# Two copies of a broadcast operand in DRAM in place of four, loaded by four transfers a token

### What does this kernel compute?

```python
beta_all = jax.nn.sigmoid(proj(W_beta) + b_beta)
def step(S, inp):
    k, v, q, beta = inp
    kn = k / (jnp.linalg.norm(k, axis=-1, keepdims=True) + 1e-06)
    retrieved = jnp.einsum('bhij,bhj->bhi', S, kn)
    delta = v - retrieved
    S = jnp.tanh(beta[..., None] * S + delta[..., None] * kn[..., None, :])
    Sq = jnp.einsum('bhij,bhj->bhi', S, q)
    return (S, Sq * jax.nn.silu(Sq))
```

### What was edited?

The decays are stored in two copies. The load of a token is split by image group into four transfers, each of 32 partitions, and within each the partitions take copy 0 and copy 1 in turn. The wait counts four transfers.

```diff
-COPIES = 4
+COPIES = 2
...
 def load_beta(sp, beta_rows, beta, t, s, beta_in):
 
-    rows = beta_rows[t // STEPS, :, :, t % STEPS].rearrange("n c (a f) -> (n c) a f", a=1)
-    sp.dma_start(beta[s][:], rows.broadcast_to([B4 * COPIES, NCELL // COPIES, B8 * E])).then_inc(beta_in[s], 16)
+
+    for n in range(B4):
+        rows = beta_rows[t // STEPS, n, :, t % STEPS].rearrange("(a c) f -> a c f", a=1)
+        sp.dma_start(beta[s][NCELL * n:NCELL * (n + 1)], rows.broadcast_to([NCELL // COPIES, COPIES, B8 * E])
+                     ).then_inc(beta_in[s], 16)
...
             for t in range(T):
-                pool.wait_ge(beta_in[t % AHEAD], 16 * (t // AHEAD + 1))
+                pool.wait_ge(beta_in[t % AHEAD], 16 * B4 * (t // AHEAD + 1))
```

### What does the profiler show before the change?

One profiled execution on the slowest core, in us unless ns is written; L12 is line 12 of the kernel. 1 busy time (PEld: TensorE's weight loads), 2 busy tenths in 40 slices (PEclk: granted clock), 3 DMA queues, 4 the chain that ended last, 5 costly groups with the idle time before them and its releaser, 6 DMA issues. The chain is left out here.

```text
span 767.8 us, 13857 instructions
## 1 busy us (share of the span) xinstructions
PE 608.4 (79%) x4952; PEld 380.7 (50%) x4953; DVE 350.0 (46%) x703; ACT 300.7 (39%) x642; POOL 355.6 (46%) x334
## 2 busy tenths in 40 slices
PE   4978759867887888565987777617999999999990
PEld 3745423323333333243766666514676666667660
DVE  2567755544565556455346784372111111111114
ACT  1344434544455555466005676602222222222220
POOL 3577657877898999600355553011222222222110
PEclk9999977999899999876997999857999999999995
DMA  9246249999999999177000000370010001000106
GB/s 326 93 138 184 76 134 231 218 218 206 229 220 213 221 216 217 28 308 315 12 1 3 0 0 1 121 281 24 26 34 30 27 23 33 28 27 26 28 1 205
DMA packets 47173, 90.66 MB, mean 118 GB/s; under 512 B 18005, under 2 KB 35446, under 8 KB 42136
## 3 DMA queue, kind: packets, MB, share of 16 engines
q1 hardware_dynamic: 43192, 82.85, 40.2%
q0 software_dynamic: 2496, 5.91, 2.5%
q10 hardware_dynamic: 1440, 1.31, 0.5%
HBM read 76.15 MB, written 13.50 MB: 117 GB/s over the span
## 5 line engine op out<-in xcount | busy, mean ns | idle before, releaser
L559 POOL TENSOR_TENSOR new_state<-beta,state 128x1024 f32<-128x1024 f32 x76 | 179.2, 2368 | 31.7 <-DMA beta<-beta_rows 17.6
L605 DVE TENSOR_TENSOR new_state<-new_state,ps 128x1024 f32<-128x1024 f32 x76 | 92.8, 1222 | 84.4 <-PE ps L637 45.9
L1447 PE MATMUL ps<-ueries_or_expert_weights,xT_tile 128*128 x416 | 129.9, 466 | 0.8 <-ACT xT_tile L1485 0.8
L566 ACT ACTIVATE state<-new_state 128x1024 f32<-128x1024 f32 x76 | 80.3, 1057 | 99.9 <-DVE new_state L605 99.9
L1447 PEld LDWEIGHTS ps<-ueries_or_expert_weights,xT_tile 128*128 128x128 f32 x416 | 78.2, 193 | 41.0 <-issue 3.3
L1358 POOL DMA_INDIRECT x_tile<-x_rows,token_and_pick_of_slot x26 | 27.0, 1038 | 149.3 <-PE ps L1425 105.4
L1518 DVE TENSOR_TENSOR hidden<-ps,gate 128x352 f32<-128x352 f32 x52 | 27.3, 525 | 133.3 <-ACT gate L1502 133.3
L637 PE MATMUL ps<-delta,keys_turned 32*128 32x256 f32 x608 | 57.2, 444 | 31.9 <-DVE delta L600 31.3
L1460 PE MATMUL ps<-expert_wd,hiddenT 128*128 (+1 forms) x312 | 76.8, 388 | 1.0 <-ACT hiddenT L1495 1.0
L1460 PEld LDWEIGHTS ps<-expert_wd,hiddenT 128*128 128x128 f32 (+1 forms) x312 | 55.1, 189 | 15.5 <-issue 9.9
L1416 POOL DMA_INDIRECT y_rows<-y_tile,token_and_pick_of_slot x26 | 26.4, 1014 | 76.8 <-DVE y_tile L1524 76.8
(11 more groups left out here) (214 smaller groups left out, 964.7 us busy)
## 6 DMA issues: line engine op xcount, KB each, us to landing
beta<-beta_rows SPq DMA_DIRECT2D x38, 1024.0 KB, 14.7
expert_wd<-in_wd SPq DMA_DIRECT2D x1, 6144.0 KB, 18.5
ueries_or_expert_weights<-in_wg SPq DMA_DIRECT2D x8, 704.0 KB
ueries_or_expert_weights<-in_wu SPq DMA_DIRECT2D x8, 704.0 KB
beta_rows<-betas SPq DMA_DIRECT2D x40, 128.0 KB, 2.3
ueries_or_expert_weights<-in_xT SPq DMA_DIRECT2D x10, 384.0 KB, 4.3
y_picks<-y_rows SPq DMA_DIRECT2D x10, 256.0 KB, 4.9
v_rows<-v_parts SPq DMA_DIRECT2D x10, 192.0 KB, 1.9
```

The source lines that it names most:

```text
L559: pool.tensor_tensor(Tb[a][:], beta[t % AHEAD][:, HALF * W * a:HALF * W * (a + 1)], S[a][:], ALU.mult).then_inc(t_ready[a], 1)
L566: act.activation(S[a][:], Tb[a][:], ACT.Tanh).then_inc(s_ready[a], 1)
L605: dve.tensor_tensor(tb, tb, ps[:, U:U + HALF, W * a:W * a + W], ALU.subtract).then_inc(a_ready[a], 1)
L1447: mm = pe.matmul(ps[:, bank + k, 0:HALF], xT[:, s, i * P:(i + 1) * P], w[:, ds(e, 1), i, k * HALF:(k + 1) * HALF].rearrange("q a n -> q (a ...
```

### How long did it take before?

| what | us |
|---|---|
| median of three runs | 771.13 |
| the profiled execution, its time | 769.61 |
| its span | 767.8 |
| first decay multiply of the scan starts | 111.96 |
| last decay multiply starts (the second half of token 37) | 316.7 |
| GpSimd, busy in the multiplies | 179.2 |
| one issue of a decay load on SyncE, median | 0.55 |
| a decay load from issue to landing, min, median, max | 7.8, 14.7, 19.8 |

### What was expected?

It took GpSimd (4.93 us a token) and decay transfers to bound the scan. Thirty-eight tokens at 6.0 us, less three loaded ahead, plus some 10 us for weights made about 222 against 207: 15 us more, 785 us, range 752 to 830.

### What happened to the run time?

New time over old: 1.0252, so slower.

The kernel takes 788.91 us after the change (787.61 to 793.51) against 770.98 before: a ratio of 1.0252, interval 1.0209 to 1.0295. The profiled execution took 793.51 us with a span of 791.7 us, the longest of its four, so its scan shows a few us more than the medians differ by.

The account below looks back on a forecast made before the run.

Parts of the forecast that it names:

- The scan is bound by GpSimd at 4.93 us a token and by the decays' transfers close above it, with no slack: Scan over 38 tokens: GpSimd starts a token every 4.93 us when fed, 5.7 us when starved; DMA engines 0.96 busy.
- Runs read by 16 partitions in place of 8 are dearer: Decay loads in the scan: sharing makes them cost nearly twice the engine time a byte, so more sharing makes them dearer.
- The prediction named the transfers to 32 partitions: Decay loads in the scan: each transfer goes to 32 partitions; listed as part of the change, with no size given.
- A tenth slower: Scan: the mean step rises from 5.45 us to about 6.0, making about 222 us against 207, 15 us more.
- 10 us for the stage weights: Scan: some 10 us added for loading the stage weights, which share the DMA engines with the decays.
- Few tokens are still fed in time: Scan: with no slack left at about 6.0 us a token, few tokens get their decays in time.
- Three more issues cost SyncE 1.65 us a token: SyncE's queue in the scan: three added issues a token at 0.55 us each, some 1.65 us.
- Halved stores are worth about 1 us at the end of the front stage: Front stage, engines only about half busy: halving the decay stores gains about 1 us at its end.
- Strongest way to the other side: Scan: alternating copies bring loads under 4.93 us, 17.6 us of waits go, near 753 us; faster by over 1%: 0.3.

### Why the time was forecast well and the cause was not

The main cause of the loss is where each transfer writes. The change loads a token by four transfers, each into 32 partitions that stand together, and these move data more slowly: 198 GB/s at a DMA share of 0.96, between 120 and 280 us of the trace, against 218 GB/s at 0.98 for the one transfer into 128 partitions. With the same four transfers, the same reads and the same issues, and only the targets changed to every second partition of the same half, the kernel took 772.77 us in place of 788.91, only 3 us more than the kernel before on that chip (769.59). With the targets on every fourth of all 128 partitions it took 754.56, and the DMA moved 240 GB/s with time to spare.

Point by point:

- *The scan is bound by GpSimd at 4.93 us a token and by the decays' transfers close above it, with no slack.* Right. GpSimd's waits for decays rose from 17.6 to 47.6 us at unchanged work, the scan from 207.1 to 231.1 us in the profiled run, and what follows stayed (448.7 and 447.6 us), so the loss went to the end in full.
- *Runs read by 16 partitions in place of 8 are dearer, as it is the sharing that makes the decay loads dear.* This is the step that failed. With two copies, 16 readers a run and one transfer for all 128 partitions the kernel took 773.43 us against 771.73, a ratio of 1.0025 (0.999 to 1.006). And with 16 readers a run and the targets spread over all partitions the engines moved 273 GB/s at full share (240 at 0.88, an estimate), more than the 222 of the kernel before with its eight readers. The prediction named the transfers to 32 partitions too, but only as a part of the change, and put no price on them; that was the term that counted.
- *A tenth slower: a mean step of about 6.0 us a token, a scan of about 222 us, 15 us more.* The size was near, by luck. The kernel lost 18 us; in the trace 231.1 us over 38 tokens is 6.08 us, and the rate fell by 9% (218 to 198 GB/s). But the tenth stood for the reads alone, which cost nothing that could be measured. The sum was off too: 35 tokens at 6.0 us and 10 us for the stage weights make 220, not 222; the 10 us stood on no row; and the mean step that was scaled holds the first tokens and the weights already. All 38 at 6.0 us make 228, or 21 us more.
- *Few tokens are still fed in time.* Right: GpSimd waited 31 times for decays and 8 times for ScalarE, where it had been 15 and 24.
- *Three more issues cost SyncE 1.65 us a token.* They cost 2.48 - 0.55 = 1.93 us where none was held up, and used up its waits for free buffers. As a cause they are second at most. With two of the four issues moved to ScalarE the kernel still took 786.74 us; with all four left on SyncE and each transfer on every second partition of one half it took 772.77, with the targets spread over all partitions 754.56. Issues can cost by themselves: five loads of 16 bytes a token, added to the kernel before, took it from 768.5 to 780.24 us, with SyncE's issues filling 5.3 us a token. The four issues of the change left only 3 us of loss once the targets stood apart.
- *Halved stores are worth about 1 us at the end of the front stage.* Not seen: the first multiply of the scan starts at 112.96 us, and started at 111.96.
- *Strongest way to the other side: alternating copies makes the reads faster, near 753 us.* The reads did not become faster (773.43 us, one transfer). A time near it, 754.56 us, came by the very removal of the waits that was reckoned, but only once the four transfers were spread over all partitions. That kernel multiplies the state with decays of other image groups; to use it, the state would have to lie in the partitions in the same order, which no run tried.

The Trainium skill, page SBUF — State Buffer, section "Door 1: The DMA port swizzle", says that a transfer's bandwidth depends on how many of 16 ports its partitions reach, that partitions 0 to 31 and 0 to 63 reach the same eight of them, and gives 189 and 196 GB/s for those ranges at 1 MiB against 328 GB/s for all 128. One comparison agrees in direction: four transfers of which each stays in one half of the partitions moved 198 or 219 GB/s with the engines full, and transfers that reach over both halves 240 GB/s. Two do not. By that rule alone the two placements within a half should move alike; standing together took 788.91 us and every second partition of 64 took 772.77. And the one transfer into all 128 partitions should beat those that stay in a half; it moved 218 GB/s at 0.98, and those on every second partition 219 at 0.98. So the measurement decides: the loss of the change comes from the close standing, not from the half. What makes close standing slow is open; no run here parts it further. Open too is whether the other 18 us, from every second partition of a half to every fourth of all, come from leaving the half or from the doubled distance.

Also open is why four spread transfers beat the single transfer into all 128 partitions (754.56 us against 773.43 with the same runs read). They fill the partitions in another order; no run changed that order within one transfer.

### What carries over to other kernels?

When a load is split, look at which partitions each piece writes before counting bytes or issues: pieces that each fill a block of 32 partitions moved 198 GB/s, pieces of the same size over every second partition of one half 219, over every fourth of all 128 partitions 240. Where an engine waits for a stream whose transfers are at full share, a loss of a tenth in rate went straight into the time here (18 us), and so did issues that filled more than a token's time on their queue (12 us); where the stream had time to spare, the same four issues cost nothing that showed. A guess at the size that comes out right proves no cause: change the reads, the writes and the issues one at a time.

### What did the runs show of the hardware that was not expected?

- Which partitions a transfer writes was worth 34 us here at equal bytes, reads and issues (788.91 to 754.56), 16 of them within one half of the partitions (788.91 to 772.77).
- Sixteen readings of the same 8 KB run, with neighbours on different runs, were as fast as eight from one of four copies (773.43 and 771.73 us).
- An issue on SyncE took 0.59 us (median) for a 256 KB load and 0.55 for a 1 MB one, so a split in four costs over four times as much (2.48 us); a load of 16 bytes into one partition was issued in 0.25 us.
